# A macaron block of two routed expert layers around a linear-recurrence attention: changed order of work in the first routing and at the head of the second expert stage

## The edit

Five things are edited. PE runs dummy matmuls of 512 columns (`spin`): 8 at the start, and 2 behind the transposes of every batch of the first scoring. The first choice is made in groups of 4, 3 and 1 batches instead of 2, 2, 2, 1 and 1, and the four `up_low` pieces move: two into the gap of `route`, two behind it. The routing tables move from the memory of the normalised rows to the second half of `x_xn`, and DVE's wait for the stores of those rows goes. At the head of the second expert stage, the last two batches are normalised on DVE (`normalise_last`) instead of ACT, behind the first two `x_lo` and the last `place`; the late part of the tile list is cut into seven parts run one per tile (`list_late`). PE gets three more warm-up matmuls there.

```diff
--- before.py
+++ after.py
-        route_mem = rows_mem[:, :].bitcast(BF16)
+        route_mem = x_xn[:, TILES * D:2 * TILES * D].bitcast(BF16)
...
-        score_ps = [[y_ps[0]] * 2 + [up_ps[0]] * 2 + [up_ps[1]] * 2 + [ht_ps[0], ht_ps[1]], [y_ps[0]] * B]
+        score_ps = [[y_ps[0]] * 4 + [up_ps[0]] * 3 + [up_ps[1]], [y_ps[0]] * B]
...
+            elif b < GROUPS2[-1][0]:
+                engine.wait_ge(xn_act_ready, B + b + 1)
             else:
-                engine.wait_ge(xn_act_ready, B + b + 1)
+                engine.wait_ge(xn_dve_ready, b - GROUPS2[-1][0] + 1)
...
                 if 3 <= i:
                     transposed_copy(1, i - 3)
             seed_x2(n_groups - 1)
-            for b in range(*GROUPS2[-1]):
-                normalise_ffn(b)
             act.preload_act_table_set("silu_and_others")
             experts(1)
...
-            def list_tiles(late):
-
-                g0, g1 = (n_groups - 1, n_levels) if late else (0, n_groups - 1)
-                s0, s1 = E * g0, E * g1
-                dve.wait_ge(ranks2_read, n_groups if late else n_groups - 1)
-                if late:
...
+            def list_tiles():
+
+                s1 = E * (n_groups - 1)
...
+            def list_late(part):
+
+                g0, s0, s1 = n_groups - 1, E * (n_groups - 1), n_segs
+                new = slice(n_groups, n_levels + 1)
+                if part < 7:
+                    step.after(step.n)
+                if part == 0:
+                    dve.wait_ge(ranks2_read, n_groups)
+                    step.mark(v.tensor_scalar(pad_row[:, :], offset[:, n_groups, :], float(ROW_BYTES), None, ALU.mult))
+                    step.after(step.mark(v.tensor_scalar(offset[:, n_levels, :], offset[:, n_groups, :], float(P - 1), None, ALU.add)))
+                    step.mark(v.tensor_scalar(full[:, new, :], offset[:, new, :], 1.0 / P, -(P - 1) / (2 * P), ALU.mult, ALU.add))
+                if part == 1:
+                    step.after(step.mark(v.tensor_scalar(full[:, new, :], full[:, new, :], ROUND, ROUND, ALU.add, ALU.subtract)))
+                    step.mark(v.tensor_tensor(n_new[:, g0:n_levels, :], full[:, g0 + 1:n_levels + 1, :], full[:, g0:n_levels, :],
...
+                if part == 5:
+                    v.tensor_scalar(tile_id[:, 1:2], tile_b[:, 1:2], float(TILE_BYTES), None, ALU.mult).then_inc(listed, 1)
+                    step.after(step.mark(v.tensor_scalar(tile_q[:, 1:2], tile_sum[:, 1:2], iota_j[:, :], float(EMPTY - 1),
+                                                         ALU.add, ALU.min)))
+                    step.mark(v.tensor_scalar(tile_q[:, 1:2], tile_q[:, 1:2], 1.0 / REGION, -(REGION - 1) / (2 * REGION),
+                                              ALU.mult, ALU.add))
+                if part == 6:
+                    v.tensor_scalar(exp2_i[:, 1:2], tile_q[:, 1:2], ROUND, ROUND, ALU.add, ALU.subtract).then_inc(experts_ready, 1)
+
+            def normalise_last(b):
+
+                for t in range(BT * b, BT * (b + 1)):
+                    last = v.tensor_scalar(rows_out[:, t, 0:D], x1[:, t, 0:D], m2["val"][:, 1, t:t + 1], m2["bias"][:, t:t + 1],
+                                           ALU.mult, ALU.add)
+                last.then_inc(xn_dve_ready, 1)
...
                 all_tiles = [P, SLOT_TILES, TILES]
-                dve.wait_ge(xn_stored, 16 * B)
                 v.tensor_tensor(in_tile[:, :, :], iota_tile[:, :, :], hi[:, :].unsqueeze(1).to_broadcast(all_tiles),
                                 ALU.is_equal).then_inc(in_tile_ready, 1)
...
                 if f == 0:
-                    up_low(2)
-                    up_low(3)
+                    up_low(0)
+                    up_low(1)
                 dve.wait_ge(src_summed, f + 1)
                 step.after(step.mark(v.tensor_reduce(src_sum[:, :], tr[0][:, 0:2 * SLOT_TILES].rearrange("p (a s) -> p s a", a=2),
...
                 x_lo(0)
                 x_lo(1)
                 if f:
+                    x2_residual(n_groups - 1)
                     place(3)
-                    list_tiles(True)
+                    for b in range(*GROUPS2[-1]):
+                        normalise_last(b)
                 for j in range(SLOT_TILES + DOWN_LAG):
...
                     if j + 2 < SLOT_TILES:
                         x_lo(j + 2)
+                    if f:
+                        list_late(j)
                     if f == 0 and j >= DOWN_LAG:
                         y_moments(j - DOWN_LAG)
                     if f == 0:
...
             dve.wait_ge(const_made, 14)
-            for b0, b1 in ((0, 2), (2, 4), (4, 6), (6, 7), (7, 8)):
+            for b0, b1 in ((0, 4), (4, 7), (7, 8)):
                 choose(0, b0, b1)
-                if b1 in (6, 7):
-                    up_low(b1 - 6)
             route(0)
+            up_low(2)
+            up_low(3)
             experts(0)
...
             x2_rows(n_groups - 1)
             choose(1, *GROUPS2[-1])
-            x2_residual(n_groups - 1)
             experts(1)
...
             mm = nc.tensor.matmul
+            def spin(bank, n):
+
+                for _ in range(n):
+                    mm(bank[:, :], ones_b[:, :], ones_b[:, :].unsqueeze(1).to_broadcast([P, L // P, P]), start=True, stop=True)
+
+            pe.wait_ge(const_made, 2)
+            spin(up_ps[0], 8)
             pe.wait_ge(const_made, 6)
             pe.wait_ge(cent_loaded, 16 * 2)
             nc.tensor.transpose(rank_ps[:, 0:E], cent[:, :], ident[0:E, 0:E]).then_inc(pe_setup, 1)
...
                 x_t(0)
                 x_t(1)
                 if f:
+                    warm_up(ht_ps[1], 3)
                     ranks2(3)
                 warm_up(ht_ps[1], 3)
                 pe.wait_ge(up_lo_ready, UP_CHUNKS)
...
             for b in range(B):
                 xn_transpose(0, b)
+                spin(ht_ps[0], 2)
                 if b == 0:
```

More of the change, by code:

```diff
@@ L315, in macaron @@
         xn_pool_ready = sem("xn_pool_ready")
+        xn_dve_ready = sem("xn_dve_ready")
         xn_stored = sem("xn_stored")
@@ L920, in place @@
                 v.tensor_copy(pos2[:, tokens], pos[:, tokens]).then_inc(pos2_ready, 1)
-            def list_tiles(late):
-                g0, g1 = (n_groups - 1, n_levels) if late else (0, n_groups - 1)
-                s0, s1 = E * g0, E * g1
-                dve.wait_ge(ranks2_read, n_groups if late else n_groups - 1)
-                if late:
[L928 to L931, removed]
+            def list_tiles():
+                s1 = E * (n_groups - 1)
+                dve.wait_ge(ranks2_read, n_groups - 1)
+                new = slice(0, n_groups)
                 step.after(step.mark(v.tensor_scalar(full[:, new, :], offset[:, new, :], 1.0 / P, -(P - 1) / (2 * P),
@@ L934, in list_tiles @@
                 step.after(step.mark(v.tensor_scalar(full[:, new, :], full[:, new, :], ROUND, ROUND, ALU.add, ALU.subtract)))
-                step.after(step.mark(v.tensor_tensor(n_new[:, g0:g1, :], full[:, g0 + 1:g1 + 1, :], full[:, g0:g1, :], ALU.subtract)))
+                step.after(step.mark(v.tensor_tensor(n_new[:, 0:n_groups - 1, :], full[:, 1:n_groups, :],
+                                                     full[:, 0:n_groups - 1, :], ALU.subtract)))
                 step.after(step.mark(v.tensor_tensor_scan(
-                    seg_start[:, s0 + 1:s1 + 1], ones_f[:, s0:s1], n_new[:, g0:g1, :].rearrange("p g e -> p (g e)"),
-                    seg_start[:, s0:s0 + 1], ALU.mult, ALU.add)))
@@ L939, in list_tiles @@
[L939 to L945, removed]
@@ L946, in list_tiles @@
-                end = s1 + 1 if late else s1
-                step.after(part)
-                step.after(step.mark(v.scalar_tensor_tensor(started[:, s0:end], seg_start[:, s0:end], iota_j[:, :], seg_step[:, s0:end],
-                                                            ALU.is_le, ALU.mult)))
-                col = slice(int(late), int(late) + 1)
-                step.after(step.mark(v.tensor_reduce(tile_sum[:, col], started[:, 0:end], axis=AX.X, op=ALU.add)))
-                step.after(step.mark(v.tensor_scalar(tile_b[:, col], tile_sum[:, col], iota_j[:, :], float(EMPTY), ALU.add, ALU.min)))
@@ L953, in list_tiles @@
-                v.tensor_scalar(tile_id[:, col], tile_b[:, col], float(TILE_BYTES), None, ALU.mult).then_inc(listed, 1)
-                step.after(step.mark(v.tensor_scalar(tile_q[:, col], tile_sum[:, col], iota_j[:, :], float(EMPTY - 1), ALU.add, ALU.min)))
-                step.after(step.mark(v.tensor_scalar(tile_q[:, col], tile_q[:, col], 1.0 / REGION, -(REGION - 1) / (2 * REGION),
-                                                     ALU.mult, ALU.add)))
-                v.tensor_scalar(exp2_i[:, col], tile_q[:, col], ROUND, ROUND, ALU.add, ALU.subtract).then_inc(experts_ready, 1)
+                    seg_start[:, 1:s1 + 1], ones_f[:, 0:s1], n_new[:, 0:n_groups - 1, :].rearrange("p g e -> p (g e)"),
@@ new lines, in list_tiles @@
```

(35 more changed lines are left out.)

## The computation

```python
x = x + 0.5 * _L0_ffn_ref(_layernorm(x), scale, centroids, up_w, down_w)
x = x + _L0_attn_ref(_layernorm(x), W_rkv, b_rkv, W_o, b_o, nu_log, gamma_log)
x = x + 0.5 * _L0_ffn_ref(_layernorm(x), scale, centroids, up_w, down_w)

def _L0_ffn_ref(x, scale, centroids, up_w, down_w):   # 8 experts, 128 -> 2*256 -> 128
    xn = _rms_norm(x, scale)
    ids = jnp.argmin(_dist2(xn, centroids), axis=-1)  # one expert per token
    out = zeros_like(x)
    for e in range(8):
        a, g = jnp.split(xn @ up_w[e], 2, axis=-1)
        out = where((ids == e)[..., None], (a * silu(g)) @ down_w[e], out)
    return out + x
```

## Where the time went without the edit

| | |
|---|---|
| time, median of 3 runs | 288.67 us (287.67 to 289.37) |
| profiled execution | 288.49 us, span of its trace 286.8 us |
| PE busy | 246.0 us (86%) |
| PE weight loads | 184.3 us (64%) |
| DVE busy | 195.1 us (68%) |
| ACT busy | 191.1 us (67%) |
| POOL busy | 153.5 us (54%) |
| mean granted TensorE clock | 0.966 |

### Profiler output for the unedited kernel

How to read it: one execution, slowest core, us unless ns; L and a number is a source line. 1 busy time by engine, 2 the same in 40 slices (tenths; PEclk the granted TensorE clock), 3 DMA queues, 4 the chain that set the end, 5 groups by cost and what they waited for, 6 DMA issues and landing times. The chain is left out here.

```text
span 286.8 us, 5689 instructions
## 1 busy us (share of the span) xinstructions
PE 246.0 (86%) x1349; PEld 184.3 (64%) x1349; DVE 195.1 (68%) x694; ACT 191.1 (67%) x499; POOL 153.5 (54%) x181
## 2 busy tenths in 40 slices
PE   3996037999999997599999999999866899999991
PEld 2996034699999994143544655656443699999990
DVE  3975895598777776335586996899985666665550
ACT  2459510698888886549277387575736798888870
POOL 8270005777777577777100005337575777666666
PEclk9999999999999999669999999999995999999998
DMA  6999501234454845212000000001123545411100
GB/s 189 238 341 222 89 0 26 49 87 96 96 111 84 97 113 115 57 48 57 22 1 0 2 1 31 30 25 41 41 86 114 163 135 145 138 56 49 47 21 8
DMA packets 27879, 23.49 MB, mean 82 GB/s; under 512 B 4538, under 2 KB 24137, under 8 KB 27848
## 3 DMA queue, kind: packets, MB, share of 16 engines
q1 hardware_dynamic: 23304, 13.86, 18.9%
q0 software_dynamic: 4544, 9.26, 14.5%
HBM read 13.18 MB, written 10.38 MB: 82 GB/s over the span
## 5 line engine op out<-in xcount | busy, mean ns | idle before, releaser
L510 POOL DMA_INDIRECT slot_scratch<-rows_mem,pos x32 | 33.0, 1030 | 59.8 <-ACT rows_mem L759 35.7
L1048 DVE TENSOR_TENSOR hid<-up_ps,silu 128x256 f32<-128x256 f32 x78 | 33.1, 425 | 36.2 <-ACT silu L616 35.3
L499 POOL DMA_INDIRECT gathered<-xn_scratch,src_tok x39 | 37.2, 955 | 35.5 <-DVE src_tok L1029 23.9
L1443 PEld LDWEIGHTS y_ps<-down_half,ht 128*128 128x128 f32 x312 | 46.2, 190 | 7.1 <-issue 1.2
L1443 PE MATMUL y_ps<-down_half,ht 128*128 x312 | 47.8, 276 | 0.2
L523 POOL DMA_INDIRECT out<-rows_mem,x_xn x36 | 35.4, 982 | 15.3 <-issue 12.9
L608 ACT ACTIVATE xt_hi<-tr,cols 128x128 fp32r<-128x128 f32 x78 | 28.6, 367 | 20.7 <-PE tr L1407 20.6
L1416 PE MATMUL up_ps<-up_hi,xt_hi 128*128 x78 | 38.5, 494 | 3.1 <-DVE xt_lo L1039 3.1
L515 POOL DMA_INDIRECT x_xn<-y_scratch,pos_i x32 | 31.3, 978 | 11.5 <-issue 9.4
L616 ACT ACTIVATE silu<-up_ps 128x256 f32<-128x256 f32 x78 | 29.9, 384 | 6.2 <-PE up_ps L1418 6.2
L1039 DVE SCALAR_TENSOR_TENSOR xt_lo<-tr,cols,xt_hi 128x128 fp32r<-128x128 f32 x78 | 27.1, 349 | 6.3 <-ACT xt_hi L608 6.3
(11 more groups left out here) (251 smaller groups left out, 543.7 us busy)
## 6 DMA issues: line engine op xcount, KB each, us to landing
x_xn<-slot_scratch SPq DMA_DIRECT2D x39, 72.0 KB, 1.9
y_scratch<-y_out SPq DMA_DIRECT2D x13, 201.0 KB, 3.3
xn_scratch<-rows_mem SPq DMA_DIRECT2D x8, 260.0 KB, 6.8
x_xn<-in_L_attn_inputs SPq DMA_DIRECT2D x8, 256.0 KB, 4.5
up_raw<-in_L_ffn_up_w SPq DMA_DIRECT2D x1, 2048.0 KB, 9.1
slot_scratch<-empty_row SPq DMA_DIRECT2D x9, 72.0 KB, 6.4
gathered<-xn_scratch,src_tok POOLq DMA_INDIRECT x39, 3.3
out<-rows_mem,x_xn POOLq DMA_INDIRECT x36
```

The lines of the kernel that those rows point to most:

```text
L499: pool.indirect_dma_start(gathered[:, j % GATHER_BUFS, :], None, xn_dram, bass.IndirectOffsetOnAxis(ap=src_tok[:, j:j + 1], axis=0)).then_ ...
L510: pool.indirect_dma_start(slot_dram, bass.IndirectOffsetOnAxis(ap=pos2[:, t:t + 1], axis=0), rows_out[:, t, :], None).then_inc(scattered[g ...
L1048: v.tensor_tensor(hid[:, n % HID_BUFS, :], up_ps[n % 2][:, 0:HID], silu[:, n % 2, :], ALU.mult).then_inc(hid_ready, 1)
L1443: last = mm(y_ps[n % 2][:, 0:D], ht[:, n % HT_BUFS, c * P:(c + 1) * P], down_half[:, at], start=c == 0, stop=c == 1)
```

## Timing with the edit

Change in run time: -3.4%.

The changed kernel takes 278.66 us (median; 277.84 to 280.69), the kernel before 288.63 us: a ratio of 0.9663 with a 95% interval of 0.963 to 0.9696, so 10 us less. (Executions in a slower state, here one of 286.31 us with a mean granted clock of 0.895 against 0.922 to 0.939 in the others, stay out of ranges and ratios, not out of the medians.) The profiled execution took 280.69 us, with a span of 279.0 us.

A forecast was written before the change was run, and what follows sets the result against it. Where the change acts, no engine is full and a chain of waits sets the time. From 288.7 us, minus 6.5 for the first routing and minus 2 for the second head, gives 280.2 us, range 277.5 to 285.

The forecast's parts named there:

- PE at full rate, and DVE free of the `up_low` pieces: First routing: spins bring PE to full rate, both `up_low` pieces leave DVE's chain of choices; ranks start at 25 to 26 us.
- The free tables: First routing: moved tables matter only because the stores would now end behind the route; no size of their own.
- The moved `up_low` pieces: After the first choices: the pieces fit in PE's summing of the sources and the first gather's latency; no size given.
- The routing's term of 6.5 us: First routing: ranks start at 25 to 26 us instead of 32.34, minus 6.5 us.
- The second head: Head of the second expert stage: DVE reaches the first hidden product near 220.5 us instead of 223.34, minus 2 us.
- the parts of the list then cost DVE some of that: Second expert stage, first rounds: the late list's parts take back some of DVE's gain, leaving minus 2 us.
- The slower side: First routing: PE stays at half rate, spins add 0.9 us per batch, second head gives nothing; about 291 us, chance 0.04.

## Review

### Why the prediction was right, and where a step was off

The forecast was 280.2 us, 8.5 less than the kernel before, and the time 278.66, 10 less. The main cause of the 10 us is the first routing: its ranks (the counting matmuls that start the sort) start at 24.70 us instead of 32.34, and the first expert matmul at 44.77 instead of 50.89. The second cause is the head of the second expert stage, 12.06 us instead of 15.41 from the first tile list to the first hidden product. Runs that undid each part alone lost it again. The two gains, 6.12 and 3.35 us, make 9.5 of the 10 us; the rest is less than what PE's clock in the attention moves from trace to trace.

- **PE at full rate, and DVE free of the `up_low` pieces.** The forecast said that dummy matmuls (spins) have to bring PE to its full rate, and that two pieces of weight splitting (`up_low`) have to leave DVE's chain of choices, to start the ranks at 25 to 26 us. That held, and they came a little earlier still, at 24.70. Without the spins the ranks came at 28.64, with the old order of choices and pieces on DVE at 29.37; neither does it without the other. PE's first low-rate work went into the spins as expected, eight in 3.60 us. On the page of "TensorE: Matmul & The Clock Gate" the Trainium skill says (What's actually happening) that the throttled state is the default and that activity releases it; the trace agrees, since four transposes that took 1.1 us in the kernel before take 0.66 us once the clock has risen, at 6.95 us (those at 4.94 us, right behind the first spins, still took 1.12).
- **The free tables.** The forecast gave the moved routing tables no term of their own and said that they matter only because the stores of the normalised rows would now end behind the route. With the tables put back in the memory that these stores read, and the ranks at 24.50, DVE stood still for 3.98 us ahead of the first table, the first gather came 3.88 us later and the span was 3.8 us longer. So the remark was right, and the tables are a condition of half of the routing's gain.
- **The moved `up_low` pieces.** The step that failed: "The moved `up_low` pieces fit in PE's summing of the sources and in the latency of the first gather." The first two fit. The last two fit DVE's free time but collide with POOL's work: while they run, POOL's second gather takes 2.47 us instead of 0.95, the second tile comes late, and 1.5 us of the 7.6 are lost before the first up matmul. With the old order, or with these pieces moved to POOL, the gather took 0.95 us. The routing's term of 6.5 us was thus nearly right at the first up matmul (6.12) as the sum of two misses: 7.64 us at the ranks, less 1.5. That part of the hit is luck.
- **The second head.** The term of 2 us for the head of the second expert stage was too small: it measured 3.35. The mechanism was right. DVE reaches the first hidden product behind its eight normalisations, near 220 us on the old kernel's scale (forecast 220.5); a second trace of the changed kernel, whose `silu` was ready 1.5 us ahead of the product, has the same 12.06 us. What failed is that "the parts of the list then cost DVE some of that". From the first hidden product to the last sum the kernel takes 57.4 us with the late tile list in seven parts as in one piece. PE sets the pace there (busy 56.9 us of the 57.4, DVE 36.0), and DVE has room in each tile for two or three small operations.
- **The slower side.** The forecast's way to about 291 us was that PE stays at half rate and the ranks start at 35. That did not come: the latest ranks of any trace with spins and the new order were at 29.71 us, where PE's clock fell in the middle of the scoring. But PE does not hold the full rate safely.
- **What the sum left out.** At the start of the attention PE runs in part at its lower clock, for longer or shorter: the same program spent 13.7 us there in one trace and 3.4 us in another, and the spans differ by 3.7 us, of which 3 lie between the warm-up ahead of the attention and the first tile list. The forecast had no term for it; the range covered it.

### What to carry to other kernels

When an engine's work is moved into its own idle time, ask which other engine works in that time and whether the two collide; DVE's idle time behind the route was the very time in which POOL issues the gathers. An earlier start pays only as far as the next event that does not move with it: here the end of the stores of the normalised rows, so the routing tables had to leave the memory which those stores read in the same change. And judge a change of a few microseconds by stretches of the trace between two events, not by the span alone, when a clock that comes and goes lies between.

### What the runs showed of the hardware

- DVE and POOL can hold each other up, in both directions. Two DVE subtractions of 128x1024 with both inputs in SBUF held a gather issue of POOL for 1.5 us; POOL's subtraction of the same kind held two DVE operations on 16 elements for 1.0 and 1.9 us, while the two DVE operations beside it that read one input from PSUM took their usual 0.69 and 0.41 us. The page "SBUF — State Buffer" of the Trainium skill says (Who interferes with whom), of DVE instructions in a two-port mode, that whoever issues first gets the pair of SBUF ports which the two engines share for the whole instruction and that the other fully blocks; the trace agrees, as the second held DVE operation (28.53 + 2.05 = 30.58 us) ends with POOL's work at 30.54. That the held operations ran in such a mode is not shown.
- Two spins of 512 columns per batch do not hold PE's clock for sure. In eight traces with the same scoring on PE the clock rose between 3.9 and 7.0 us. It fell after the last scores, at 23.1 to 24.0 us, in four of them, and at 20.9, 19.0 (twice) and 14.7 us in the others; where it fell at 19.0 the ranks came 1 us later, at 14.7 us 5 us later. The fall goes with the rise: in the four traces in which the clock rose after 6 us it fell behind the scores, and in the four in which it rose before 5.4 us it fell during them. No kernel is in both groups, but what was edited in the second one acts only after 25 us. Why the rises differ stays open.
- The clock digits of a profile can mislead where a trace has no clock record yet. The profile of the kernel before shows 9 in the first seven slices, though the scores ran at half rate there; its first clock record is at 52.1 us. So the mean granted clock fell from 0.966 to 0.922 with the change, since a stretch at the lower level (24.0 to 47.9 us) is recorded now and none was before 52.1 us, while PE's scoring became faster. The durations of known matmuls are the safer reading.
